# A four-stage graph network on one core: running counts summed by VectorE, scans in halves

### What does this kernel compute?

```python
def _egnn_conv(x, src, dst, edge_attr, W_msg, W_edge, W_root, b):      # twice
    msg = x[src] @ W_msg + edge_attr @ W_edge
    agg = jax.ops.segment_max(msg, dst, num_segments=x.shape[0])
    agg = jnp.where(jnp.isneginf(agg), 0.0, agg)
    return agg + x @ W_root + b
def _sage_layer(h, src, dst, W_l, b_l, W_r):                           # twice
    agg = jax.ops.segment_sum(h[src], dst, num_segments=N_NODES)
    ...
def gcn_conv(x, W, b, src, dst, deg_inv_sqrt):                         # three times
    h = x @ W
    norm = deg_inv_sqrt[src] * deg_inv_sqrt[dst]
    out = jax.ops.segment_sum(h[src] * norm[:, None], dst, num_segments=N)
    ...
```

### What was edited?

The third matmul, the scaled identities and ScalarE's copy of the sums go. VectorE computes the running count itself, from PSUM, by one multiply-add for each step, two steps behind the one-hots. The step sums go round three PSUM banks instead of two. To free the bank, the reset tile is halved; ScalarE fills half as much, and the scan runs as two scans that read the same half tile.

```diff
 PE, edge_terms (each step):
-                    sums = psM[j % 2][:, 0:CW]
+                    sums = step_sums[k % 3]
                     pe.wait_ge(onehot_ready, k + 1)
-                    pe.wait_ge(acc_ready, k + 1)
+                    if k >= 3:
+                        pe.wait_ge(acc_ready, k)
                     pe.matmul(sums, LO[:, j, 0, :], RHS[:, j, 0, :], start=True, stop=False)
-                    pe.matmul(sums, LO[:, j, 1, :], RHS[:, j, 1, :], start=False, stop=False)
-                    pe.wait_ge(acc_ready, k + 2)
-                    pe.matmul(sums, KI[:, j, :], ACC[:, (j - 1) % CS, :], start=False, stop=True).then_inc(counted, 1)
+                    pe.matmul(sums, LO[:, j, 1, :], RHS[:, j, 1, :], start=False, stop=True).then_inc(counted, 1)
 ScalarE:
-        def count_steps(m, u):
-            ...
-            for j in range(CS):
-                keep = nc.scalar.activation(KI[:, j, :], ident[:, :], ACT.Copy,
-                                            scale=STEP[:, 4, u * CS + j:u * CS + j + 1])
-            keep.then_inc(keep_ready, 1)
-            for j in range(CS):
-                act.wait_ge(flushed[j], 16 * (m * SLOTS + u + 1))
-                act.wait_ge(counted, k0 + j + 2)
-                nc.scalar.copy(ACC[:, j, :], psM[j % 2][:, 0:CW]).then_inc(acc_ready, 1)
                 nc.scalar.copy(reset_cols[:, :, 1:K9],
-                               reset[:, u * S:(u + 1) * S].unsqueeze(1).broadcast_to([P, DIM, S])).then_inc(resets_ready, 1)
+                               reset[:, u * S:(u + 1) * S].unsqueeze(1).broadcast_to([P, DIM // 2, S])).then_inc(resets_ready, 1)
 VectorE, running_pass:
+            def one_hots(n):
+                j = n % CS
+                for a in range(2):
+                    ts(LO[:, j, a, :], iota16[:, 0:P], STEP[:, 2 + a, n:n + 1], None, ALU.is_equal)
+                    hot = ts(RHS[:, j, a, :], iota16[:, :], STEP[:, a, n:n + 1], None, ALU.is_equal)
+                hot.then_inc(onehot_ready, 1)
+
+            def accumulate(n):
+                j, k = n % CS, m * HALF + n
+                dve.wait_ge(flushed[j], 16 * (k // CS + 1))
+                dve.wait_ge(counted, k + 2)
+                dve.wait_ge(acc_ready, k + 2)
+                stt(ACC[:, j, :], ACC[:, (j - 1) % CS, :], STEP[:, 4, n:n + 1], step_sums[k % 3], ALU.mult, ALU.add).then_inc(acc_ready, 1)
+
             for u in range(SLOTS):
-                dve.wait_ge(counted, m * HALF + u * CS + 1)
                 for j in range(CS):
-                    ...
+                    one_hots(u * CS + j)
+                    if u * CS + j >= 2:
+                        accumulate(u * CS + j - 2)
                 ...
-                nc.vector.tensor_tensor_scan(out=max_flat[b], data0=reset_flat, data1=max_flat[b], initial=0.0,
-                                             op0=ALU.add, op1=ALU.max).then_inc(scanned, 1)
+                half = DIM // 2 * K9
+                for c in range(2):
+                    columns = max_flat[b][:, c * half:(c + 1) * half]
+                    scan = nc.vector.tensor_tensor_scan(out=columns, data0=reset_flat, data1=columns, initial=0.0,
+                                                        op0=ALU.add, op1=ALU.max)
+                scan.then_inc(scanned, 1)
+            for n in range(HALF - 2, HALF):
+                accumulate(n)
```

More of the change, by code:

```diff
@@ L152, in build @@
     ring1 = ring0 + CS * (CW + P)
-    KI = BUF[:, ring1:ring1 + CS * P // 2].bitcast(BF16).rearrange("p (j c) -> p j c", j=CS)
-    ACC = BUF[:, ring1 + CS * P // 2:ring1 + CS * (P + CW) // 2].bitcast(BF16).rearrange("p (j c) -> p j c", j=CS)
+    ACC = BUF[:, ring1:ring1 + CS * CW // 2].bitcast(BF16).rearrange("p (j c) -> p j c", j=CS)
     CNT16 = BUF[:, :].bitcast(BF16).rearrange("p (r c) -> p r c", r=3)
@@ L197, in build @@
     scales = scales_flat.rearrange("p (c k) -> p c k", k=K9)
-    reset_flat = psX[:, 0:DIM * K9]
+    reset_flat = psX[:, 0:DIM // 2 * K9]
     reset_cols = reset_flat.rearrange("p (c k) -> p c k", k=K9)
@@ L275, in build @@
     psM = [psA, psB, psX]
+    step_sums = [psA[:, 0:CW], psB[:, 0:CW], psX[:, 512:512 + CW]]
     STEP_PS = psO[:, :].rearrange("p (a k) -> p a k", a=4)[:, :, 0:CH]
@@ L327, in build @@
     onehot_ready = sem("onehot_ready")
-    keep_ready = sem("keep_ready")
     counted = sem("counted")
@@ L695, in edge_terms @@
                 mm.then_inc(eterm_ready[s], 1)
-                pe.wait_ge(keep_ready, m * SLOTS + u + 1)
                 for j in range(CS):
                     k = m * HALF + u * CS + j
-                    sums = psM[j % 2][:, 0:CW]
+                    sums = step_sums[k % 3]
                     pe.wait_ge(onehot_ready, k + 1)
-                    pe.wait_ge(acc_ready, k + 1)
+                    if k >= 3:
+                        pe.wait_ge(acc_ready, k)
                     pe.matmul(sums, LO[:, j, 0, :], RHS[:, j, 0, :], start=True, stop=False)
-                    pe.matmul(sums, LO[:, j, 1, :], RHS[:, j, 1, :], start=False, stop=False)
-                    pe.wait_ge(acc_ready, k + 2)
-                    pe.matmul(sums, KI[:, j, :], ACC[:, (j - 1) % CS, :], start=False, stop=True).then_inc(counted, 1)
+                    pe.matmul(sums, LO[:, j, 1, :], RHS[:, j, 1, :], start=False, stop=True).then_inc(counted, 1)
             pe.wait_ge(acc_ready, (m + 1) * HALF + 2)
@@ L903, in node_phase @@
                 root_rows(f, NG - 1)
-        def count_steps(m, u):
-            k0 = m * HALF + u * CS
-            act.wait_ge(counted, k0 + 1)
-            for j in range(CS):
-                keep = nc.scalar.activation(KI[:, j, :], ident[:, :], ACT.Copy,
-                                            scale=STEP[:, 4, u * CS + j:u * CS + j + 1])
-            keep.then_inc(keep_ready, 1)
-            for j in range(CS):
-                act.wait_ge(flushed[j], 16 * (m * SLOTS + u + 1))
-                act.wait_ge(counted, k0 + j + 2)
-                nc.scalar.copy(ACC[:, j, :], psM[j % 2][:, 0:CW]).then_inc(acc_ready, 1)
         def attention_pass():
@@ L964, in running_pass @@
         def running_pass(f, q):
-            m = MAX_PASSES.index(q)
             stored_rows = hist.rearrange("(p t) w -> p t w", p=P)
@@ L982, in running_pass @@
             act.wait_ge(pass_begun, q + 1)
-            act.wait_ge(steps_loaded, 32 * (m + 1))
             for u in range(SLOTS):
@@ L990, in running_pass @@
                     store(u - 1)
-                count_steps(m, u)
             act.wait_ge(scanned, (q + 1) * SLOTS)
```

### What does the profiler show before the change?

The page is one execution under the profiler, slowest core; times in us unless marked ns, Lnnn a source line. Parts: engine busy times, 40 slices in busy tenths (PEclk is TensorE's granted clock), DMA queues, the critical chain, the costliest instruction groups (busy, mean ns, idle before and its releaser), DMA issues.

```text
span 8198.9 us, 90382 instructions
## 1 busy us (share of the span) xinstructions
PE 4667.0 (57%) x25456; PEld 3338.1 (41%) x25456; DVE 4705.8 (57%) x11267; ACT 2880.6 (35%) x5276; POOL 4883.4 (60%) x5030
## 2 busy tenths in 40 slices
PE   2100000000157676686766676676766599999999
PEld 1000000000144343343434343343333398999999
DVE  4765555555566666666665666666666675222222
ACT  0222222222255555555553555555555300010000
POOL 6777777777637777777776777777777600000000
PEclk6555555555565656656565656655566699999999
DMA  5333333333224444444443444444444275766767
GB/s 145 86 93 86 85 86 84 86 85 87 67 83 132 130 130 131 130 131 132 130 130 101 132 130 131 131 130 132 130 131 131 82 262 200 268 223 228 267 227 247
DMA packets 604489, 1134.08 MB, mean 138 GB/s; under 512 B 164572, under 2 KB 371823, under 8 KB 603714
## 3 DMA queue, kind: packets, MB, share of 16 engines
q1 hardware_dynamic: 322336, 440.31, 17.1%
q0 software_dynamic: 159184, 251.10, 15.1%
q10 hardware_dynamic: 122578, 438.40, 13.3%
HBM read 716.59 MB, written 412.70 MB: 138 GB/s over the span
## 4 chain that ended last, share of the span: by engine, by line
POOL 57%; PE 20%; issue 18%; DVE 3%; ACT 1%; DMA 1%; DVEq 0%; POOLq 0%; ACTq 0%; SPq 0%
POOL CG L447 55%; PE psB L725 6%; PE psX L725 6%; PE psA L725 6%; PE psO L665 1%; POOL ad_starts L459 1%; ACT X L1020 1%; POOL EG L504 1%; POOL EG L439 0%; PE psX L657 0%; PE psO L785 0%; DVE BUF L1138 0%; DVE EG L1191 0%; PE psO L668 0%; DVE halves L1195 0%
## 5 line engine op out<-in xcount | busy, mean ns | idle before, releaser
L447 POOL DMA_INDIRECT CG<-table,BUF x4704 | 4525.5, 962 | 1567.7 <-issue 1432.1
L693 PE MATMUL psO<-WE,BUF 32*128 32x96 f32 x6272 | 1082.8, 339 | 9.3 <-issue 9.3
L702 PE MATMUL psA<-BUF 128*128 128x392 bf16 x784 | 408.7, 521 | 1160.6 <-ACT BUF L910 1160.6
L1512 DVE TENSOR_SCALAR BUF<-iota,EG 128x392 bf16<-128x392 f16 x3136 | 1062.2, 339 | 0.0
L693 PEld LDWEIGHTS psO<-WE,BUF 32*128 32x128 f32 x6272 | 1005.4, 247 | 116.7 <-issue 116.7
L768 PE MATMUL psA<-ident,F 128*100 128x128 f32 x1 | 0.5, 452 | 1741.3 <-DVEq L1422 1741.3
L473 POOL CAST CG<-EG x35 | 26.9, 769 | 1291.0 <-DVEq L1192 1291.0
L1511 DVE TENSOR_SCALAR BUF<-iota,EG 128x128 bf16<-128x128 f16 x3136 | 763.9, 244 | 18.5 <-DMA EG<-step_rows 18.5
L768 PEld LDWEIGHTS psA<-ident,F 128*100 128x100 f32 x1 | 0.2, 159 | 1741.7 <-DVEq L1422 1741.7
L916 ACT CAST BUF<-psA 128x392 bf16<-128x392 f32 x784 | 380.3, 485 | 766.4 <-PE psA L705 766.4
L1521 DVE TENSOR_TENSOR XTQ<-CG,psO 128x768 f32<-128x768 f32 x196 | 289.0, 1475 | 604.7 <-DMA CG<-table,BUF 604.7
(11 more groups left out here) (275 smaller groups left out, 8653.1 us busy)
## 6 DMA issues: line engine op xcount, KB each, us to landing
BUF<-counts SPq DMA_DIRECT2D x245, 784.0 KB, 5.8
BUF<-counts ACTq DMA_DIRECT2D x245, 784.0 KB, 6.4
counts<-BUF SPq DMA_DIRECT2D x1572, 98.0 KB
hist<-CG ACTq DMA_DIRECT2D x392, 384.0 KB, 2.6
hist<-CG ACTq DMA_DIRECT2D x196, 416.0 KB, 2.6
CG<-table,BUF POOLq DMA_INDIRECT x4704
BUF<-in_edge_attr SPq DMA_DIRECT2D x392, 128.0 KB
table<-TB SPq DMA_DIRECT2D x14, 336.0 KB, 2.7
```

The source lines that it names most:

```text
L447: pool.indirect_dma_start(out=rows_in[:, u % RING, k, :], out_offset=None, in_=tab, in_offset=bass.IndirectOffsetOnAxis(ap=SRC[:, u * S + ...
L693: mm = pe.matmul(ETERM[:, s, k // 4, (k % 4) * DIM:(k % 4 + 1) * DIM], EA[:, s, k, :], WE[:, m, :], start=True, stop=True)
L702: pe.matmul(sums, LO[:, j, 0, :], RHS[:, j, 0, :], start=True, stop=False)
L1512: hot = ts(RHS[:, j, a, :], iota16[:, :], STEP[:, a, column], None, ALU.is_equal)
```

### How fast was the old version?

| | |
|---|---|
| time, median of 3 runs | 8199.65 us (8192.9 to 8202.93) |
| time of the profiled execution | 8200.7 us |
| its span | 8198.9 us |
| GpSimd busy | 4883.4 us (60%) |
| VectorE busy | 4705.8 us (57%) |
| TensorE matmul busy | 4667.0 us (57%) |
| ScalarE busy | 2880.6 us (35%) |
| chain that ended last | GpSimd 57%, of it the gathers of L447 55%; TensorE 20%; issue 18% |

### Did it help?

The kernel needs nearly the same time, 0.35% more.

The changed kernel takes 8226.88 us (median, 8221.01 to 8230.59) where the kernel before takes 8197.43 us beside it: a ratio of 1.0035, with an interval of 1.0025 to 1.0045. It is slower by about 29 us. The prediction was 8192 us, a small gain; its range of 8145 to 8235 us takes in the measured time, but on the side of a loss.

A forecast was written before the change was run, and what follows sets the result against it. GpSimd was taken as the bound before and after, at 10.16 us a slot, 392 slots about 3980 us. VectorE's 9.4 us stays under that; about 8 us less gather stretch gave 8192 us, range 8145 to 8235.

The forecast's parts named there:

- What bounds the kernel: In the two running passes GpSimd sets the pace: gathers of 965 ns plus 305 ns issue, eight making 10.16 us a slot.
- VectorE's new load: VectorE's slot work: 7.1 us, plus 2.2 for four multiply-adds, 0.1 for the split scan; 9.4 us, under 10.16.
- new wait on TensorE: In the running passes, none expected on VectorE, because the sums are two steps old when it wants them.
- The strongest way to the other side: Multiply-adds wait or take 0.85 us each; VectorE bounds at 10.6 us a slot, some 8360 us; slower by over 0.2%: 0.24.
- the stretch of the gathers by VectorE's one-hots: Gathers beside one-hots in running passes: 25 ns above floor, 78 us in all; spreading one-hots gains 3 ns each, 8 us.
- the floor of a gather: A gather just after the one-hots takes 0.94 us; the mean of 965 ns was put 25 ns above that.

### Why was the prediction wrong?

**What bounds the kernel: right.** The prediction said that GpSimd's gathers set the pace of the running passes before and after. In the changed kernel each gather is still followed by 305 ns of issue and no other idle time, and VectorE, which adds to the gathered rows, still waits about 0.98 us a slot for them.

**VectorE's new load: right.** Forecast were 9.4 us of work a slot. A gather and its issue now take 973 + 305 ns, eight of them 10.22 us; less 0.98 us of waiting that leaves about 9.2 us. The multiply-add took 613 ns where 552 ns had been taken from another row, and VectorE showed no new wait on TensorE or on the store of the running count.

**The strongest way to the other side: did not happen.** It was VectorE as the bound, at some 8360 us. The kernel was slower, but not for that reason.

**The step that failed** was the size and sign of one term, the stretch of the gathers by VectorE's one-hots. The prediction said: "The same one-hots spread over a longer stretch touch more gathers, each more lightly; the breaks may let GpSimd in sooner", and took a gain of about 3 ns a gather, 8 us in all. Instead the 3136 gathers of the running passes went from 964 to 973 ns in the mean. The gathers' busy time in the whole kernel rose by 28.6 us (4525.5 to 4554.1 us), and that is the 29 us by which the kernel is slower. They were touched more, but not more lightly: in the changed kernel 1273 gathers start beside a one-hot and take 1007 ns in the mean, where it was 1170 with 998 ns. Nor did the breaks (the multiply-adds between the one-hots of two steps) let them through: another 591 start clear of one-hots, meet them later and take 961 ns, where an unhindered one takes 944.

The working has smaller slips, which do not decide the outcome: the floor of a gather was read as 0.94 us, and counted from 944 ns the stretch before was 62 us in all, not 78; 3 ns on 3136 gathers are 9.4 us, not 8; and a step loses one ScalarE copy beside its keep factor, not two.

**The main cause, shown:** VectorE's one-hots (16-bit, from SBUF to SBUF) hold up GpSimd's gathers that start beside them, and the change moved the one-hots against the gathers: 1090 gathers now start during a step's last one-hot, half of them take 1017 ns or more instead of 944, and they make 74 of the 90 us that all gathers now lose (62 us before). That it is the one-hots was tried on the kernel before, with its scan halved. With the one-hots computed in 32 bit from PSUM, which makes each nearly twice as long (617 ns for 338), the gathers took 946 ns in the mean, the 1969 that start beside one-hots as well, and the kernel 0.73% less than before. In that run the other engines did the same work as in the kernel with the halved scan alone, so it is the one-hots and nothing beside them. The Trainium skill says why that may be, in "SBUF — State Buffer", section "Who interferes with whom": a `tensor_scalar` in a mode that uses both of VectorE's SBUF ports takes the port that GpSimd needs, also for making its DMA descriptors, while an instruction with at most one SBUF input outside those modes does not contend. The traces agree: up to 1.40 us for a gather that starts beside the one-hots (though not every one is late), 945 ns beside multiply-adds alone and 946 ns beside one-hots from PSUM. No run shows in which mode the one-hots ran, and whether PSUM, the 32 bits or the longer operation frees the gathers was not separated.

**What sets the size is mostly where in the one-hots a gather starts, not how many one-hots there are or how widely they are spread.** Seven kernels have the same sixteen 16-bit one-hots a slot, and their times lie between 0.9949 and 1.0064 of the time before. With the multiply-adds moved behind the one-hots, so that these ran together again, the kernel took 0.64% more than before; with the scan halved and the one-hots of the kernel before spread by idle copies of 392 elements, 0.51% less; with 448 elements, as much as before (0.9993). The halved scan alone, which delays the one-hots by some 50 ns, cost 0.27%, and that is the whole change's 0.35% within the noise. But the same halved scan stands in kernels that are faster than before, so the parts of the change don't add up, and none of them can be called its cause by itself: alone, the scan moved the one-hots to a worse place; in the whole change, the steps of 1.32 us drew gathers, which alone come every 1.25 us, into a rhythm in which many start at a step's last one-hot and end about 73 ns late.

**What stays open:** the multiply-adds with the scan left whole were not run. Open is also why steps with a multiply-add settle in the bad rhythm where steps with a copy of about the same length settle in it less (1.0035 against 0.9993). That the length of VectorE's own work alone decides was refuted: with multiply-adds of 336 columns the step should have been 1.26 us, but the one-hots then waited for the gathers and 726 of 1172 steps stayed at about 1.32 us; the time fell by 0.36% where 0.8% was forecast. At which point of a gather the one-hots get in its way isn't seen in the records beyond this: gathers that met one-hots only after their start took 943 to 949 ns in the mean in six kernels with the 16-bit one-hots, and 961 ns in the changed one.

### What carries over to other kernels?

When GpSimd's indirect gathers set the pace, look at what VectorE runs at the moment at which each gather starts, and at the mean of a gather as a sum over all of them: 30 ns on 3136 gathers are 94 us. Work given to VectorE's idle time need not be free even where VectorE keeps idle time, and a shift of 50 ns in when its instructions run cost 0.27% here. Where VectorE has room, a slower form can be the faster choice: here it was one-hots in 32 bit that read PSUM.

### What did the runs show of the hardware?

- A gather beside the one-hots isn't always late: with idle copies of 392 elements between the steps, 1507 gathers started beside one-hots and took 958 ns in the mean, against 1056 ns with the one-hots in one run.
- The hindrance goes both ways. A one-hot of 128 columns that mostly takes 0.23 to 0.24 us took 0.38 us behind a multiply-add of 392 columns and 0.44 us behind one of 336, and ended with the gather beside it. Only in the second case did it cost VectorE time: the third one-hot started 0.30 us after the second instead of 0.23 us.
- With the third matmul gone, TensorE's granted clock in the running passes was lower, and neither GpSimd nor VectorE came to wait for TensorE. The windows of the kernel before and then of the changed one (busy time and instructions of PE, PEld, DVE, ACT, POOL; granted clock; DMA share; GB/s):

```profile
2620.00:4390.00 1770.00, 1238.97 (x4929) 680.87 (x4928) 1194.18 (x3263) 944.88 (x1711) 1337.89 (x1387) 0.59 0.46 129
```

```profile
2620.00:4390.00 1770.00, 1214.57 (x4214) 691.96 (x4214) 1565.88 (x4109) 338.61 (x341) 1339.51 (x1378) 0.50 0.45 129
```

The granted clock of 0.50 is the lower of its two levels, 1.2 GHz; TensorE's matmuls now wait for VectorE's one-hots before each step (246 us between 3000 and 4200 us). Its busy time hardly moved (1239 and 1215 us) although it had 715 matmuls less, and ScalarE's fell from 945 to 339 us: neither showed in the time.
